# An embedding-bag MLP: the last 64 rows as two tiles of 32, the program unrolled, the indices read in place

## The edit

The tiles become 128, 128, 128, 64, 32, 32. A tile of 32 rows gives each quarter of the partitions two of the eight lookups, so that a chunk of it takes 4 gathers (8 for 64 rows, 16 for 128), and the total stays 832. Its matmuls write to four strips of 32 columns. The loops of the program are written out. The gathers read `idx_all` directly. The five row buffers become one ring of 80 columns, of which the last tile uses 32. In the last tile the slabs of layers 1 and 2 go to the rest of that ring, the six slots, and the place of the first `w2`, once its product is done. `y` is stored by tile.

```diff
-LOOP_TILES = 2
-TILES = [128, 128, 128, 64, 64]
-REDUCED_AFTER = [[1, 1, 1, 1, 1, 1], [1, 1, 1, 1, 1, 1], [2, 2, 2, 2, 2, 2], [3, 2, 0, 2, 2, 0], [0] * 6]
-BAG_UNITS = [[4, 4, 4, 1]] * (FULL + 1) + [[4, 4, 3, 1, 1]]
+TILES = [128, 128, 128, 64, 32, 32]
+REDUCED_AFTER = [[1] * 6, [1] * 6, [2] * 6, [2] * 6, [1] * 6, [0] * 6]
+BAG_UNITS = [[4, 4, 4, 1]] * 5 + [[4, 4, 4, 1]]
+RING, LAST_RING = 80, 32
+AREA = 16
...
+    def h_blocks(self, n):
+        share = HIDDENS[n] // self.side
+        width = max(P, share // 2)
+        return [Block(at, width, at // P, width // P) for at in range(0, share, width)]
+    def f_blocks(self):
+        quads = QUADS // self.side
+        if quads > 1:
+            return [Block(s * QUAD, QUAD, s * QCHUNKS, QCHUNKS) for s in range(quads)]
+        return [Block(0, 2 * P, 0, 2), Block(2 * P, QUAD - 2 * P, 2, 1)]
...
+def home(tile, i):
+    if not tile.last or i < FC:
+        return i % SLOTS
+    ring = [at % SLOTS for at in range(FC - SLOTS, FC)]
+    areas = [SLOTS + a for a in range(RING // AREA)]
+    w2 = SLOTS + len(areas)
+    inner = areas[LAST_RING // AREA:] + ring + areas[:LAST_RING // AREA] + [w2, w2 + 1]
+    if i < 2 * FC:
+        return inner[i - FC]
+    return w2 + 2 + i - 2 * FC
...
         @block.gpsimd
-            def copy_indices(round_, pair):
-                begin, end = (k * DMAS for k in PAIRS[pair])
-                nc.gpsimd.tensor_copy(idx_now[:, begin:end],
-                                      idx_all[:, bass.ds(round_ * (FC * DMAS) + begin, end - begin)],
-                                      ).then_inc(idx_copied, 1)
...
-            with pool.Fori(0, ROUNDS - 1) as round_:
-                rest_of_round(round_)
...
+            for at, chunk in enumerate(CHUNKS):
+                if chunk.index == LOADED_FIRST:
+                    pool.wait_ge(idx_in, 16)
+                if chunk.after:
+                    pool.wait_ge(rows_added, chunk.after)
+                for g in range(chunk.columns):
+                    nc.gpsimd.indirect_dma_start(
+                        rows[:, (chunk.begin + g) * DIM:(chunk.begin + g + 1) * DIM], None, table_d,
+                        bass.IndirectOffsetOnAxis(ap=idx_all[:, chunk.index + g:chunk.index + g + 1], axis=0),
+                    ).then_inc(rows_in[at % LANDINGS], 16)
...
                 def step(at, s):
                     for j in range(tile.side):
-                        column = (j * blocks + s) * width
-                        last = nc.tensor.matmul(acc[s][j * m:(j + 1) * m, 0:width], source[:, order[at][0], 0:m],
+                        last = nc.tensor.matmul(acc[s][j * m:(j + 1) * m, 0:blocks[s].width],
+                                                source[:, order[at][0], 0:m],
+                                                weights_at(at)[:, column:column + blocks[s].width],
```

More of the change, by code:

```diff
@@ L35 @@
 HIDDENS = (1024, 1024, 512)
+LAYERS = len(HIDDENS)
 FC = IN_DIM // P
@@ L66, with __init__ @@
+REDUCED_AFTER = [[1] * 6, [1] * 6, [2] * 6, [2] * 6, [1] * 6, [0] * 6]
+EARLY = [0] + [sum(r) for r in REDUCED_AFTER[:-1]]
+BAG_UNITS = [[4, 4, 4, 1]] * 5 + [[4, 4, 4, 1]]
+RING, LAST_RING = 80, 32
+AREA = 16
+LOADED_FIRST = 2 * FPC * LOOKUPS
 SLOTS = 6
-BANKWISE = {"full": [(3, 4)] * 3, "half": [(1, 4)] * 3, "last": [(1, 4), (4, 4), (4, 2)]}
+SLABS = LAYERS * FC
 HEAD = 2
-IDENT, HALVES, CONSTS = 0, P, 2 * P
+class Block:
+    def __init__(self, first, width, base, chunks):
+        self.first, self.width, self.base, self.chunks = first, width, base, chunks
@@ new lines, with __init__, rests, order @@
+class Tile:
+    def __init__(self, t):
+        self.t, self.m = t, TILES[t]
+        self.side = P // self.m
+        self.lookups = LOOKUPS // self.side
+        self.columns = FPC * self.lookups
+        self.last = t == LAST
+    def h_blocks(self, n):
[7 more added lines that the diff above has]
+        return [Block(0, 2 * P, 0, 2), Block(2 * P, QUAD - 2 * P, 2, 1)]
+    def rests(self):
+        quads = QUADS // self.side
+        return [(j, s * QUAD + QCHUNKS * P) for j in range(self.side) for s in range(quads)]
+    def order(self, blocks, chunks):
+        share = chunks // self.side
+        return [(j * share + block.base + i, u) for u, block in enumerate(blocks)
+                for j in range(self.side) for i in range(block.chunks)]
+    def h_order(self, n):
+        return self.order(self.h_blocks(n), HC[n])
+    def f_order(self):
+        return self.order(self.f_blocks(), FC - 1) + [(FC - 1, len(self.f_blocks()))]
+    def bag_order(self):
+        units = BAG_UNITS[self.t]
+        return list(enumerate(u for u, count in enumerate(units) for _ in range(count)))
+    def slabs(self):
+        return [(n, k) for n in range(LAYERS) for k, _ in (self.f_order() if n else self.bag_order())]
+    def h_bankwise(self, n):
+        return {1: 3, 2: 1, 4: 4}[self.side]
+    def f_bankwise(self, n):
+        return HC[n] // 2 if self.side == 4 else 4
@@ new lines, with units_before, banks_before @@
+ALL = [Tile(t) for t in range(len(TILES))]
+def units_before(t, n=0, features=False):
+    at = 0
+    for tile in ALL[:t]:
+        at += sum(len(tile.h_blocks(i)) + len(tile.f_blocks()) + 1 for i in range(LAYERS))
+    tile = ALL[t]
+    at += sum(len(tile.h_blocks(i)) + len(tile.f_blocks()) + 1 for i in range(n))
+    return at + (len(tile.h_blocks(n)) if features else 0)
+def banks_before(t, n=0, features=False):
+    at = 0
+    for tile in ALL[:t]:
+        at += sum(len(tile.h_blocks(i)) + len(tile.f_blocks()) for i in range(LAYERS))
+    tile = ALL[t]
+    at += sum(len(tile.h_blocks(i)) + len(tile.f_blocks()) for i in range(n))
+    return at + (len(tile.h_blocks(n)) if features else 0)
@@ new lines, in bag_units_before, with __init__, lay_out_chunks @@
+def bag_units_before(t):
+    return sum(len(BAG_UNITS[i]) for i in range(t))
+class Chunk:
+    def __init__(self, t, k, begin, index):
+        self.t, self.k, self.begin, self.index = t, k, begin, index
+        self.columns = ALL[t].columns
+        self.after = 0
+def lay_out_chunks():
+    chunks, held, at = [], [0] * RING, 0
+    index = 0
+    for tile in ALL:
+        if tile.last:
+            at = 0
+        for k in range(FC):
+            limit = LAST_RING if tile.last else RING
+            if at + tile.columns > limit:
+                at = 0
+            chunk = Chunk(tile.t, k, at, index)
+            chunk.after = max(held[at:at + tile.columns])
+            for c in range(at, at + tile.columns):
+                held[c] = len(chunks) + 1
+            chunks.append(chunk)
+            at += tile.columns
+            index += tile.columns
+    return chunks
@@ new lines, with landed @@
+CHUNKS = lay_out_chunks()
+COLUMNS = sum(c.columns for c in CHUNKS)
+LANDINGS = 20
+def landed(at):
+    return sum(16 * CHUNKS[i].columns for i in range(at % LANDINGS, at + 1, LANDINGS))
+def home(tile, i):
[8 more added lines that the diff above has]
+    return w2 + 2 + i - 2 * FC
@@ new lines, in loads, with used_before @@
+def loads(t, i):
+    slot = home(ALL[t], i)
+    return (sum(home(ALL[b], at) == slot for b in range(t) for at in range(SLABS))
+            + sum(home(ALL[t], at) == slot for at in range(i + 1)))
+def used_before(t, i):
+    slot = home(ALL[t], i)
+    for b in range(t, -1, -1):
+        for at in reversed(range(i if b == t else SLABS)):
+            if home(ALL[b], at) == slot:
+                return b * SLABS + at + 1
+    return 0
+IDENT, HALVES, QUARTERS = 0, P, P + P // 2
+CONSTS = P + P // 2 + P // 4
@@ L78 @@
 PARAMS = LIN_W + FC
[L81 to L125, removed]
@@ L128, in slot_of @@
[L128 to L168, removed]
@@ L171, in over_tiles, with of_block @@
[L171 to L186, removed]
+def of_block(ap, tile, block):
+    return ap.rearrange("p (j c) b -> p c j b", j=tile.side)[:, block.base:block.base + block.chunks]
@@ L189, in recommender, with by_side @@
+def by_side(ap, tile, block):
+    return ap[:, 0:block.chunks * P].rearrange("p (i j b) -> p i j b", i=block.chunks, j=tile.side)
 def recommender(nc, idx_d, table_d, consts_d, params_d, lin_b_d, w1_d, w2_d, out_d):
@@ L195, in sem @@
             return ctx.enter_context(nc.semaphore(name))
-        idx_all = sb("idx_all", [P, ROUNDS * FC * DMAS], I32)
-        idx_now = sb("idx_now", [P, FC * DMAS], I32)
-        rows = [sb(f"rows{i}", [P, DMAS * DIM]) for i in range(ROW_BUFS)]
+        idx_all = sb("idx_all", [P, COLUMNS], I32)
+        rows = sb("rows", [P, RING * DIM])
         bags = sb("bags", [P, FC, P])
@@ L262, in load @@
                 n, k = tile.slabs()[i]
[L263 to L285, removed]
@@ L289, in _ @@
+                sp.dma_start(slab_at(slot, HIDDENS[n]), w1_d[n][k * P:(k + 1) * P, :]).then_inc(slab_in[slot], 16)
+            for tile in ALL:
+                for i in range(SLABS):
+                    load(tile, i)
             sp.wait_ge(y_ready, len(TILES))
-            sp.dma_start(out_d, y).then_inc(stored, 16)
```

(157 more changed lines are left out.)

219 lines of the change are left out of this document (97 added, 122 removed).

## The computation

```python
V, D, F, L, B = 125000, 64, 26, 8, 512
IN_DIM = F * D                       # 1664
HIDDENS = (1024, 1024, 512)
pooled = emb_table[x].sum(axis=2)    # x: (512, 26, 8) indices; 8 looked-up rows of 64 floats are added
feat = pooled.reshape(B, -1)         # (512, 1664)
for w1, b1, w2, b2 in layers:        # three layers
    h = relu(feat @ w1 + b1)         # (512, h)
    feat = relu(h @ w2 + b2 + feat)  # (512, 1664)
return sigmoid(feat @ lin_w + lin_b) # (512, 1)
```

## Where the time went without the edit

| | |
|---|---|
| time, median of three | 1121.71 us |
| span of the profiled execution | 1119.9 us |
| GpSimd busy | 800.7 us (71%) |
| TensorE busy | 555.1 us (50%) |
| chain that ended last | POOL 71%, issue 22%, PE 5%, DMA 1% |
| last gather ends, its rows land | 1052.4, 1055.1 us |
| rest of the span behind the landing | 64.8 us, of which pieces "PE acc" of the chain 49.7 us |
| DMA, mean over the span | 117 GB/s |

### Profiler output for the unedited kernel

The page is one execution under the profiler, slowest core; times in us unless marked ns, Lnnn a source line. Parts: engine busy times, 40 slices in busy tenths (PEclk is TensorE's granted clock), DMA queues, the critical chain, the costliest instruction groups (busy, mean ns, idle before and its releaser), DMA issues.

```text
span 1119.9 us, 7122 instructions
## 1 busy us (share of the span) xinstructions
PE 555.1 (50%) x2457; PEld 299.0 (27%) x2457; DVE 165.8 (15%) x173; ACT 96.9 (9%) x202; POOL 800.7 (71%) x864
## 2 busy tenths in 40 slices
PE   0000002016999603003999912103699985786498
PEld 0000001002546301001445501001354652344244
DVE  0101010010221300101212311010121221211111
ACT  0000000000101300000112210000010220111012
POOL 6777777777777777777777777777777777777400
PEclk9999997558999956556999965656899996988699
DMA  9911113115263413113362611312435455546370
GB/s 371 407 39 26 27 26 102 26 26 157 65 213 93 138 26 102 26 26 102 118 186 53 204 26 35 92 27 71 149 93 148 151 188 163 205 136 212 131 258 20
DMA packets 57919, 130.51 MB, mean 117 GB/s; under 512 B 16804, under 2 KB 16932, under 8 KB 57893
## 3 DMA queue, kind: packets, MB, share of 16 engines
q1 hardware_dynamic: 28660, 85.81, 21.9%
q0 software_dynamic: 26624, 27.32, 12.1%
q10 hardware_dynamic: 2608, 17.04, 3.8%
HBM read 130.09 MB, written 0.00 MB: 116 GB/s over the span
## 4 chain that ended last, share of the span: by engine, by line
POOL 71%; issue 22%; PE 5%; DMA 1%; DVE 0%; POOLq 0%; ACT 0%; DVEq 0%
POOL rows L318 70%; PE acc L563 4%; DMA rows<-table,idx_now 1%; POOL idx_now L298 1%; PE turned L521 0%; DVE bags L363 0%; DMA idx_all<-idx 0%; DVE summed L377 0%; POOLq L190 0%; POOLq L298 0%; ACT by_batch L445 0%; PE lin_ps L646 0%; PE turned L510 0%; POOLq L309 0%; ACT hidden L451 0%
## 5 line engine op out<-in xcount | busy, mean ns | idle before, releaser
L318 POOL DMA_INDIRECT rows<-table,idx_now x832 | 794.4, 955 | 249.7 <-issue 249.4
L563 PE MATMUL acc<-slot,feat 128*64 128x256 f32 (+3 forms) x1012 | 255.5, 465 | 8.4 <-DMA slot<-w 5.9
L507 PE MATMUL turned<-consts,bags 128*128 128x128 f32 x39 | 10.5, 407 | 499.4 <-DVE bags L363 499.4
L563 PE MATMUL acc<-w_sb,hidden 128*128 128x416 f32 (+1 forms) x800 | 239.0, 524 | 15.9 <-ACT hidden L451 15.8
L363 DVE TENSOR_REDUCE bags<-rows 128x128 f32<-128x1024 f32 (+1 forms) x65 | 99.1, 1538 | 594.5 <-DMA rows<-table,idx_now 594.5
L563 PEld LDWEIGHTS acc<-slot,feat 128*64 128x64 f32 (+1 forms) x1012 | 131.7, 176 | 111.7 <-issue 87.6
L507 PEld LDWEIGHTS turned<-consts,bags 128*128 128x128 f32 x39 | 6.4, 198 | 505.6 <-DVE bags L363 505.2
L563 PEld LDWEIGHTS acc<-w_sb,hidden 128*128 128x128 f32 (+1 forms) x800 | 109.6, 170 | 115.3 <-issue 90.5
L438 ACT ACTIVATE feat<-turned 128x512 f32<-128x512 f32 (+4 forms) x21 | 9.1, 433 | 584.7 <-PE turned L507 527.6
L377 DVE TENSOR_TENSOR summed<-turned,feat 128x384 f32<-128x384 f32 (+2 forms) x63 | 30.7, 488 | 188.9 <-PE turned L521 132.6
L445 ACT ACTIVATE by_batch<-acc 128x416 f32<-128x416 f32 (+3 forms) x78 | 38.2, 490 | 230.4 <-PE acc L563 230.2
(11 more groups left out here) (13 smaller groups left out, 29.6 us busy)
## 6 DMA issues: line engine op xcount, KB each, us to landing
slot<-w SPq DMA_DIRECT2D x125, 512.0 KB, 4.7
slot<-w SPq DMA_DIRECT2D x60, 256.0 KB, 3.5
w_sb<-w ACTq DMA_DIRECT2D x2, 6656.0 KB, 37.0
rows<-table,idx_now POOLq DMA_INDIRECT x832, 2.4
w_sb<-w ACTq DMA_DIRECT2D x1, 3328.0 KB, 56.4
rows<-w SPq DMA_DIRECT2D x5, 512.0 KB, 7.7
rows<-w SPq DMA_DIRECT2D x5, 256.0 KB, 3.7
idx_all<-idx SPq DMA_DIRECT2D x1, 384.0 KB, 8.2
```

Of the source, the lines that this page charges most:

```text
L318: nc.gpsimd.indirect_dma_start(rows[k % ROW_BUFS][:, g * DIM:(g + 1) * DIM], None, table_d, bass.IndirectOffsetOnAxis(ap=idx_now[:, k * DM ...
L507: last = nc.tensor.transpose(out, bag, ident)
L563: last = nc.tensor.matmul(acc[s][j * m:(j + 1) * m, 0:width], source[:, order[at][0], 0:m], weights_at(at)[:, column:column + width], star ...
```

## Timing with the edit

Slower: a run takes 0.87% more time than it did.

The kernel after took 1131.74 us (median of four, 1129.10 to 1135.77), the kernel before 1122.22 us in the same comparison. The ratio is 1.0087, 95% interval 1.0067 to 1.0108: about 10 us slower. The prediction was 1097 us.

A forecast was written before the change was run, and what follows sets the result against it. GpSimd was taken to bound the kernel until its last gather, then the last tile's network on TensorE. 1121.7 - 7 (index copies) - 21 (tail) + 3 (slabs) = 1096.7 us; predicted 1097 us, range 1086 to 1109.

The forecast's parts named there:

- 21 us off the tail behind the last landing: From last landing to end: 64.8 us become some 44, mainly as 50 us of matmuls become 29.
- The 3 us for slabs: Last tile's first layer: TensorE waits for slabs of w1 and may be a few microseconds late; 3 us added.
- the 65 that the prediction gave them: Last 65 us of gathering: a whole 32-row network and the next one's first layer must pass, about 23 MB.
- The start of the tail: End of gathering: the tail, some 44 us, was counted from the last landing, at 1055 us before, 7 us earlier after.
- The way to a slower kernel that the prediction named: Last tile: slab loads delay its first layer some 20 us past the last landing, about 1128 us; slower had chance 0.05.
- The strips: Tail matmuls on TensorE: four strips stream half the columns per strip; 50 us become 25, with 29 allowed.
- The 7 us for the index copies: GpSimd's gathers: 28 index copies, 6.1 us, and a little loop overhead leave; last landing 7 us earlier.

## Looking back

### Why the prediction was wrong

The prediction forecast 1097 us: 7 us off the gathers, 21 us off the tail behind the last landing, 3 us back for slab transfers. Measured were 1131.7 us. The main cause is that the two networks of 32 rows are bound by the transfer of `w1` and not by TensorE. Each tile loads all of `w1`, 17 MB, through a few slots, however few its rows. When only an eighth to a quarter of each slab was loaded for these two tiles, all matmuls kept, the kernel took 1097.9 us, 34 us less than the full change; the same cut on the kernel before changed nothing (1122.5 against 1122.1). A little over half of what the cut took from the two networks was idle time of TensorE, mostly waits for slabs (17.1 us of waits, 2.7 with thin slabs). The rest was the lower clock around these waits: the two networks kept TensorE busy for 96.7 us, and for 81.5 us with thin slabs.

**The 3 us for slabs: the step that failed.** The prediction did see the demand, "about 23 MB or 350 GB/s" where a busy stretch had shown 319, and then priced it at 3 us. With the bytes of the slabs nearly gone the kernel was 34 us faster, so this term was short by some 30 us. (The 16.6 MB for one pass over `w1` were slightly low too: the queue moved 17.0 MB more for the sixth tile, which makes the demand about 24 MB, or 367 GB/s.) That it would be large could be seen: a rate reached in a busy stretch is not a mean, since the slots are full while the second product of a layer runs and the transfers stop (57 GB/s from 1026 to 1031 us). The first small network took 69 us at a mean of 260 GB/s, although single stretches reached 404. An estimate from these numbers: 24 MB at 260 GB/s are 92 us, 27 more than the 65 that the prediction gave them. Three more slots with the same bytes raised the mean to 303 GB/s and took 12 us off; nine slots from the tile of 64 rows on took 22 us off, to 1109.4 us. Nearly half of the price, TensorE's lower clock around the waits, stands nowhere in the sum.

**The start of the tail.** The sum took it for granted that the last tile's network, all but the last chunk of its first layer, is done when its last rows land. That held for the kernel before. In the new one the tile of 64 rows ends at 1001.4 us, the first small network takes 69 us more, and the last one begins at 1070.7 us with its whole first layer before it. The last landing had also moved, from 1055 to about 1073 us, mostly because GpSimd waited 17.6 us for ring space, but that cost nothing: with a larger ring the last gather began at 1051.2 us instead of 1067.0 and the kernel took 1133.6 us. The way to a slower kernel that the prediction named is close to what happened: slabs hold the small networks back, the last tile begins its first layer some 20 us behind the last landing, GpSimd gathers later too, about 1128 us. In the trace the last network began 16 us behind the landing of before and 2 us ahead of its own, the late gathers were an effect, and the time was 1131.7. This way had been given a chance of 5%.

That the kernel with thin slabs, at 1097.9 us, meets the forecast of 1097 is in part luck: without its 3 us for slabs the sum gives 1094. Even there the first small network ended only at 1049.0, so the last one had its first layer still before it when its last rows landed at 1054.1, 6 us later than the sum had them. It made up for this by being short: 44.3 us for the whole network.

**The strips: right.** The prediction said that four strips of 32 columns would halve the streaming time if they ran as freely as two. Without waits they did: 30 ns per instruction of 128 columns against 58, and a second product in 6.8 us for 32 rows against 12.5 for 64. The Trainium skill, TensorEngine Tiling (Array Packing), section Overview, gives up to four times for a small dimension of 32 or less, against up to two for 64; the trace of the kernel with thin slabs agrees that the step from 64 to 32 brings nearly its factor of two. None of it reached the end, because it made the network shorter than its transfers.

**The 7 us for the index copies: too large.** With the tiles as before and everything else of the change, the DMA of the last gather began 1.9 us earlier (1050.8 against 1052.7) and the kernel took 1120.0 against 1123.2 us. The 6.1 us of copies were counted as if they came on top of the gathers' gaps. The trace of the kernel before shows that a copy takes the place of most of such a gap: it starts right behind a gather, and the next gather follows after 0.16 us of issue instead of 0.30. From one gather to the next it is 1.34 us with a copy between them and 1.25 without, 0.09 us for a copy of 0.22 (345.20 to 346.54 us, for one). By this estimate the 28 copies cost 2.5 us; 1.9 us were measured. So the parts of the change are worth about -3 us (unrolled, in place) and +13 us (two tiles of 32 with their ring and order of reductions).

What stays open is how much of the remaining loss is bytes and how much is slots: with nine slots TensorE still waited 15 us for slabs, and with thin slabs and the slots as in the full change it waited under 3 us in the two small networks.

### What to carry to other kernels

When a tile of the batch is halved, what each tile loads anew is not: compare the length of its network with its bytes at the mean rate of the trace, not at the best slice, and count the whole chain of small tiles, not the last one alone. Faster matmuls off a transfer-bound path bring nothing; more buffers for the transfers won back more than the loss (here 1.2% under the kernel before, with the change's own four strips). A transfer in the chain is not a pause of the engine: ask the engine's own timeline how long it stood. If a wait of one engine looks like the cause, take away that wait alone: the 17.6 us of GpSimd here were an effect. An instruction that fits into another's issue gap costs less than its own time.

### What the runs showed of the hardware

TensorE's clock fell where it waited for slabs. In the kernel after, the granted clock was 0.80 of 2.4 GHz on the mean of the first small network and 0.91 on that of the last; with thin slabs both ran at 1.00. The fall is seen closely inside a network. From 1031 to 1036 us TensorE was busy for 1.09 of 5 us, with two waits of nearly 2 us for slabs, and from 1036 to 1041 the granted clock was 0.50. From 1075 to 1080 it was busy for 3.10 of 5 us, and from 1080 to 1090 the clock was 0.50 again. Behind such a stretch, 24 instructions of the first product took 1.51 us, 63 ns each, against the 30 ns at full clock: twice, as between 1.2 and 2.4 GHz. The clock came back while TensorE went on without long waits: from 1041 to 1046 it was busy for 4.05 of 5 us at 0.52, and from 1046 to 1051, inside the second product, for all 5 us at 1.00. So a wait for a transfer was paid for a second time in slower matmuls behind it.

A stretch of 20 us of loads reached 404 GB/s on one core, in pieces of 256 and 512 KB. The Trainium skill, DMA: Bandwidth & Descriptors, section Where 436 GB/s comes from, gives a ceiling of 435 GB/s for the fabric and a measurement of 425 GB/s for transfers of 16 MB; the mean of this stretch stays a little under both.
